# Buffers that TensorE reads are moved to multiples of 128 bytes, and rows of 368 tokens are padded to 384

**Profile.** The page is one execution under the profiler, slowest core; times in us unless marked ns, Lnnn a source line. Parts: engine busy times, 40 slices in busy tenths (PEclk is TensorE's granted clock), DMA queues, the critical chain, the costliest instruction groups (busy, mean ns, idle before and its releaser), DMA issues. The chain is left out here.

```text
span 1958.2 us, 35639 instructions
## 1 busy us (share of the span) xinstructions
PE 1842.1 (94%) x10925; PEld 1616.9 (83%) x10925; DVE 1323.2 (68%) x2679; ACT 1031.9 (53%) x2238; POOL 583.4 (30%) x910
## 2 busy tenths in 40 slices
PE   5999699999999999999999984999949999999997
PEld 4788588888888888888888874988949999999996
DVE  4999577776777776776776763545247777777773
ACT  3444455555555555555565552432136666666663
POOL 2555311111111111111111103211734445444442
PEclk9999799999999999999999986999979999999999
DMA  4345512112112112122122107572768888888884
GB/s 123 125 144 161 160 39 76 53 60 75 42 71 75 46 66 75 37 75 75 37 75 75 37 7 194 171 210 93 140 193 225 230 233 232 232 232 233 232 232 75
DMA packets 145517, 243.17 MB, mean 124 GB/s; under 512 B 43072, under 2 KB 96512, under 8 KB 140352
## 3 DMA queue, kind: packets, MB, share of 16 engines
q1 hardware_dynamic: 125840, 197.86, 32.6%
q0 software_dynamic: 19632, 44.75, 10.7%
HBM read 189.49 MB, written 53.06 MB: 124 GB/s over the span
## 5 line engine op out<-in xcount | busy, mean ns | idle before, releaser
L607 POOL TENSOR_TENSOR rs<-var,aminus_half 128x4 f32<-128x4 f32 (+2 forms) x128 | 154.8, 1209 | 774.5 <-DVE var L937 774.5
L775 PE MATMUL proj_ps<-aw,hn 128*128 (+3 forms) x1146 | 295.8, 398 | 6.2 <-DVE aw L1061 3.5
L775 PE MATMUL proj_ps<-aw,o_t 128*128 (+3 forms) x1152 | 290.5, 401 | 0.0
L775 PEld LDWEIGHTS proj_ps<-aw,o_t 128*128 128x128 f32 (+1 forms) x1152 | 208.0, 185 | 48.2
L1912 PE MATMUL egu_ps<-ext_hi,ew_hi 128*128 128x256 f32 x840 | 240.2, 286 | 6.7 <-DVE ext_lo L1977 5.8
L775 PEld LDWEIGHTS proj_ps<-aw,hn 128*128 128x128 f32 (+1 forms) x1146 | 202.1, 184 | 47.3 <-issue 4.5
L1912 PE MATMUL egu_ps<-ext_lo,ew_hi 128*128 128x256 f32 x840 | 237.7, 283 | 0.0
L1912 PE MATMUL egu_ps<-ext_hi,ew_lo 128*128 128x256 f32 x840 | 237.5, 283 | 0.0
L775 PE MATMUL kv_ps<-aw,hn 128*92 (+1 forms) x1536 | 204.2, 282 | 0.4 <-DVE aw L625 0.4
L775 PEld LDWEIGHTS kv_ps<-aw,hn 128*92 128x92 f32 x1536 | 189.6, 158 | 6.9 <-DVE aw L625 1.1
L1962 DVE TENSOR_TENSOR ew_lo<-eraw,ew_hi 128x896 fp32r<-128x896 f32 x120 | 131.1, 1092 | 80.8 <-ACT ew_hi L1855 80.8
(11 more groups left out here) (228 smaller groups left out, 4200.6 us busy)
## 6 DMA issues: line engine op xcount, KB each, us to landing
hn<-normed_t SPq DMA_DIRECT2D x32, 1472.0 KB, 7.1
eraw<-in_L_ffn_w SPq DMA_DIRECT2D x120, 224.0 KB, 3.0
eraw<-in_L_ffn_w SPq DMA_DIRECT2D x120, 192.0 KB, 3.8
eraw<-in_L_ffn_w SPq DMA_DIRECT2D x90, 256.0 KB, 4.7
sxt<-normed_t SPq DMA_DIRECT2D x8, 1472.0 KB, 8.1
normed_t<-ht POOLq DMA_DIRECT2D x16, 512.0 KB, 4.1
normed_t<-fht SPq DMA_DIRECT2D x16, 512.0 KB, 4.8
xin<-in_x SPq DMA_DIRECT2D x16, 460.0 KB
```

The costliest lines, as they stand in the source:

```text
L607: pool.tensor_tensor(rs[0:R, s, :], var[0:R, s, :], minus_half[0:R, :], ALU.pow)\
L775: mm = pe.matmul(out, lhs, rhs, start=start and n == 0, stop=stop and n == len(pairs) - 1)
```

**Starting point.**

- time, median of 3 runs: 1960.83 us (1957.66 to 1961.42)
- profiled execution: 1960.09 us, span 1958.2 us
- PE busy: 1842.1 us, 94% of the span
- PEld (weight loads) busy: 1616.9 us, 83%
- DVE, ACT, POOL busy: 1323.2, 1031.9, 583.4 us
- PE busy in 250 to 1030 us (attention): 776.52 of 780 us, granted clock 1.00
- PE busy in 1170 to 1370 us (routing, shared part): 170.45 of 200 us, granted clock 0.89
- PE busy in 1370 to 1960 us (mostly experts): 550.28 of 590 us, granted clock 0.97

**Task.**

```python
x = layer_norm(x[:, :368].reshape(128, 23, 1024), g1, b1)
h = layer_norm(x @ W + b, g2, b2)                        # 1024 -> 512
q, k, v = (n(h) @ Wq, n(h) @ Wk, n(h) @ Wv)              # 16 heads, 4 kv heads, 128 each; n = layernorm
h = h + softmax(qk_norm(q) @ qk_norm(k).T / sqrt(128)) @ v @ Wo
xf = n(h)
scores = softmax(xf @ gate_w); sel = top_k(scores + bias, 2)   # 8 experts
h = h + silu(xf @ sw1) * (xf @ sw3) @ sw2                # shared part, hidden 448
h = h + sum over the 2 chosen experts e of silu(s*xf @ w1[e]) * (s*xf @ w3[e]) @ w2[e]
```

**Patch.**

`WIDE` is 384, the next multiple of 32 columns (128 bytes) above 368. Buffers with rows of 368 tokens that TensorE reads get rows of 384, of which the first 368 are used. Small buffers (`turnstile`, `expert_of`, `entry`, `dest`, `none`) are widened, and the buffers of the attention are declared in another order. The arithmetic, the instructions and the waits are the same.

```diff
+WIDE = -(-WT // 32) * 32
-        turnstile = sb("turnstile", [P, 6])
+        turnstile = sb("turnstile", [P, 24])[:, 0:6]
...
-        hn = sb("hn", [P, 2, 2, KC, WT], F32R)
+        hn = sb("hn", [P, 2, 2, KC, WIDE], F32R)[:, :, :, :, 0:WT]
         squares = scratch[:, 0:QW]
         guess = scratch[:, QW:QW + REP * GT]
-        rden = sb("rden", [P, REP * GT])
         o_norm = scratch[:, QW + REP * GT:QW + 2 * REP * GT]
         normed = sb("normed", [P, 2, QW])
+        q_t = sb("q_t", [P, 2, REP, WIDE], F32R)[:, :, :, 0:WT]
+        k_t = sb("k_t", [P, 2, WIDE], F32R)[:, :, 0:WT]
+        v = sb("v", [GT, 2, GPW, HD], F32R)
+        p_hi = sb("p_hi", [GT, 2, WIDE], F32R)[:, :, 0:REP * GT]
+        p_lo = sb("p_lo", [GT, 2, WIDE], F32R)[:, :, 0:REP * GT]
+        o_t = sb("o_t", [P, 2, REP, WIDE], F32R)[:, :, :, 0:WT]
+        ones = sb("ones", [GT, P], F32R)
+        w = sb("aw", [P, 2, 2, KC, WCOLS], F32R)
+        w_hi, w_lo = w[:, :, 0], w[:, :, 1]
+        rden = sb("rden", [P, REP * GT])
+        e = sb("e", [GT, 2, REP * GT])
         ssq = sb("ssq", [P, 4, REP])
         var = sb("var", [P, 4, REP])
         rs = sb("rs", [P, 4, REP])
         minus_half = sb("aminus_half", [P, REP])
-        q_t = sb("q_t", [P, 2, REP, WT], F32R)
-        k_t = sb("k_t", [P, 2, WT], F32R)
-        v = sb("v", [GT, 2, GPW, HD], F32R)
-        e = sb("e", [GT, 2, REP * GT])
-        p_hi = sb("p_hi", [GT, 2, REP * GT], F32R)
-        p_lo = sb("p_lo", [GT, 2, REP * GT], F32R)
-        o_t = sb("o_t", [P, 2, REP, WT], F32R)
         other_seq = sb("other_seq", [GT, GSEQ])
-        ones = sb("ones", [GT, P], F32R)
-        w = sb("aw", [P, 2, 2, KC, WCOLS], F32R)
-        w_hi, w_lo = w[:, :, 0], w[:, :, 1]
...
-                sp.dma_start(hn[:, i, :, :, :].bitcast(F32), normed_t[bass.ds((u % TURNS_HEAD) * 2 + i, 1)]
+                sp.dma_start(hn[:, i, :, :, 0:WT].bitcast(F32), normed_t[bass.ds((u % TURNS_HEAD) * 2 + i, 1)]
...
-        turnstile = sb("fturnstile", [P, 2])
+        turnstile = sb("fturnstile", [P, 24])[:, 0:2]
...
-        xt = sb("sxt", [P, 2, 2, KC, WT], F32R)
+        xt = sb("sxt", [P, 2, 2, KC, WIDE], F32R)[:, :, :, :, 0:WT]
+        hid_hi = sb("hid_hi", [P, MC, WIDE], F32R)[:, :, 0:WT]
+        hid_lo = sb("hid_lo", [P, MC - 1, WIDE], F32R)[:, :, 0:WT]
         gated = sb("gated", [P, 2, WT])
         hidden = sb("hidden", [P, 2, WT])
-        hid_hi = sb("hid_hi", [P, MC, WT], F32R)
-        hid_lo = sb("hid_lo", [P, MC - 1, WT], F32R)
...
-        entry = sb("entry", [P, 2, HALVES, 2], U32)
-        dest = sb("dest", [P, 2, HALVES], U32)
-        none = sb("none", [P, HALVES], U32)
+        entry = sb("entry", [P, 16], U32)[:, 0:4 * HALVES].rearrange("p (a h w) -> p a h w", a=2, h=HALVES)
+        dest = sb("dest", [P, 16], U32)[:, 0:2 * HALVES].rearrange("p (a h) -> p a h", a=2)
+        none = sb("none", [P, 32], U32)[:, 0:HALVES]
...
-        expert_of = ctx.enter_context(nc.sbuf_tensor("expert_of", [1, BLOCKS], U32))
+        expert_of = ctx.enter_context(nc.sbuf_tensor("expert_of", [1, 48], U32))[:, 0:BLOCKS]
```

More of the change, by code:

```diff
@@ L1672, in on_vector @@
             then(dve.tensor_reduce(expert_f[:], passed[:], AX.X, ALU.add))
-            dve.tensor_scalar(expert_of[:], expert_f[0:1, :], float(EXPERTS - 1), None, ALU.min).then_inc(slots_ready, 1)
+            dve.tensor_scalar(expert_of, expert_f[0:1, :], float(EXPERTS - 1), None, ALU.min).then_inc(slots_ready, 1)
             dve.tensor_scalar(turnstile[:, 0:1], turnstile[:, 0:1], 1.0, None, ALU.mult).then_inc(slots_ready, 1)
@@ L1776, in on_gpsimd @@
             pool.memset(turnstile[:], 0.0).then_inc(turnstile_set, 1)
-            pool.memset(none[:], 0).then_inc(turnstile_set, 1)
+            pool.memset(none, 0).then_inc(turnstile_set, 1)
             pool.wait_ge(turnstile_set, 2)
@@ L1804, in keep_destinations @@
                     pool.wait_ge(y_added, 16 * HALVES * (n - 1))
-                pool.tensor_tensor(dest[:, i, :], entry[:, i, :, 0], none[:], ALU.add).then_inc(dest_ready, 1)
+                pool.tensor_tensor(dest[:, i, :], entry[:, i, :, 0], none, ALU.add).then_inc(dest_ready, 1)
             def add_rows(at):
```

**Outcome.** About level: a run takes 0.32% less time than it did.

The changed kernel takes 1952.03 us (median of 7 runs, 1951.36 to 1953.90) against 1957.66 us for the kernel before in the same comparison (7 runs, 1956.57 to 1961.42). The ratio is 0.9968 with a 95% interval of 0.9957 to 0.9980: about 6 us faster.

A forecast was written before the change was run, and what follows sets the result against it. The prediction took TensorE, busy for 94% of the span, as the bound. A gain of 0 to 4 us from better-placed reads against 1 to 3 us more wait for sxt netted about zero: 1960 us, range 1943 to 1969 us.

The forecast's parts named there:

- TensorE sets the pace: Whole kernel: TensorE is busy for 94% of the span, which ends in its expert matmuls; only shorter matmuls can gain.
- Misplaced reads cost at most 2 or 3 ns of some 395: 512-column matmuls of four stages: differently placed operands take 394 to 397 ns, so misplacement costs at most 2 or 3 ns.
- The line drawn through 283 and 395 ns: Straight line from egu's 256 columns to 512 columns: gives 332 ns for 368 columns, where sxt shows 337.
- A gain of 0 to 4 us, against some 1 to 3 us more wait for sxt: 2 ns on 10,925 matmuls is at most 22 us, taken as 0 to 4; cut sxt loads may add 1 to 3.
- The other term: TensorE's wait for sxt, 8.6 us in all before: some 1 to 3 us may be added by the cut loads.
- Padding cuts each load into eight, but hn stays hidden: Loads of hn and sxt become eight stretches per partition; hn lands in 7.1 us, asked for some 29 us ahead.
- The way to a slower end: Cut loads land half as late again, 4 us more on each of eight sxt loads, half exposed: about 1977 us; slower 0.20.

**Why the prediction was right in its range and missed the gain of 6 us.**

It said 1960 us with no net change as the likeliest case, and 1943 to 1969 us as the range. The kernel before took 1957.66 us and the changed one 1952.03 us, ratio 0.9968 (0.9957 to 0.9980): inside the range, but faster, which was given 0.29 against 0.51 for no change. Of the 8 us between 1960 and 1952.03 us, 5.6 us are the gain; the rest is that the kernel before took 1960.83 us in its first three runs and 1957.66 us in all seven. The range was more than four times as wide as the gain, so that the time fell into it says little for the mechanism.

**The main cause.** TensorE runs the attention without pauses (776.5 of 780 us busy between 250 and 1030 us), and its 512-column matmuls came closer together from start to start: those that load hn, the transposed tokens, from 231.2 to 229.1 ns, those that load o_t, the attention's outputs, from 232.9 to 230.2 ns. Over 2304 of them that is 5.5 us (6.4 us with the waits among them), and the attention took 966.4 us for 972.1 us. With the change in the attention alone the kernel took 1952.71 us against 1958.48 us, with an attention of 966.3 us. What shortened the time from start to start is where the streamed operand, the weights aw, lies against the loaded one, and not the multiple of 128 by itself. With aw alone moved on by 128 bytes, hn's products were 232.1 ns apart; with hn, o_t and aw all moved on by 128 bytes they were at 229.1 ns again. The layouts tried, by addresses counted from the declarations, fit one statement: no layout did better than the one with the two operands a multiple of 256 bytes apart.

| streamed minus loaded address, modulo 256 | mean from start to start, ns |
|---|---|
| aw - hn: 0 (changed; o_t moved with aw kept; all moved by 128) | 229.1, 229.8, 229.1 |
| aw - hn: 64 (aw moved by 64) | 231.0 |
| aw - hn: 128 (aw moved by 128; o_t moved by 32 and aw by 128) | 232.1, 232.0 |
| aw - hn: 192 (hn and o_t moved to 64 past a multiple of 128) | 232.6 |
| aw - o_t: 0 (changed; all moved by 128) | 230.2, 229.1 |
| aw - o_t: 64 (hn and o_t moved to 64 past a multiple of 128; aw moved by 64) | 230.3, 230.3 |
| aw - o_t: 96, 128, 224 (o_t moved by 32 and aw by 128; aw moved by 128; o_t moved by 32 with aw kept) | 233.0, 232.0, 233.0 |
| aw - hn: 0, 64, 128, 192 from row to row (rows of 368; before) | 231.5, 231.2 |
| aw - o_t: the same four with rows of 368; 32, 96, 160, 224 before | 232.3, 232.9 |
| experts' down products (ehid_lo loaded), ew2 - ehid: 160 (before), 0 (changed) | 233.7, 228.0 |
| shared part's down products: 0, 64, 128, 192 from row to row (before), 0 (changed) | 232.0, 229.2 |
| token stage's products: 64 (before), 0 (changed) | 229.7, 229.1 |

In the kernel with the change in the attention alone, the shared part and the token stage keep their addresses of before, and there they stay at 232.2 and 229.7 ns.

No run moved an operand by 256 bytes alone. But in the changed kernel aw lies 262 times 256 bytes behind hn, and ew2_hi 241 times 256 bytes ahead of ehid_hi, an even and an odd multiple, and both groups have a median of 227 ns; so a period of 512 does not fit. Why 64 bytes cost nothing for o_t, 0.6 ns in the token stage and some 2 ns for hn, is open.

**"TensorE sets the pace": right in the attention, not in the experts.** In the experts the down products came from 233.7 to 228.0 ns, and two blocks still took 32.73 us after 32.76 us. With the change in the experts alone the kernel took 1958.67 us against 1958.48 us. The pause at the end of a block grew by about what the matmuls lost, 0.11 us.

**"Misplaced reads cost at most 2 or 3 ns of some 395": it held where it paid, in part by luck.** In the attention the gain was 2.1 and 2.7 ns, but the experts' down products gained 5.7 ns, twice the bound. The bound came from comparing groups in different places and took the shared down product (394 ns) as the well-placed one. There the base of the hidden tokens lay at a multiple of 128, but their rows were 368 tokens of 4 bytes, 1472 bytes, so every second row was 64 bytes off; with padded rows the group fell to 391 ns. No group of the kernel before showed a matmul at its best, so a comparison between them could not show the cost. The line drawn through 283 and 395 ns gave 332 ns for sxt's 368 columns where 337 stood, which is 5 ns and not 2 or 3.

**"A gain of 0 to 4 us, against some 1 to 3 us more wait for sxt": the step that missed.** The 2 ns were spread over all 10,925 matmuls and then cut down, as groups that look alike differ by as much. Yet the matmuls of 256 columns gained nothing (the experts' up products 119.9 ns before and after, though their offset went from 96 to 0, and the key and value products 119.3 and 120.0 ns). The gain fell to the 3,804 of 512 columns, of which 2,304 stand in the stage that TensorE bounds: 2.1 and 2.7 ns on these are the 5.5 us. The other term was 0.1 us in place of 1 to 3 us, as TensorE waited 8.7 us for sxt after 8.6 us.

**"Padding cuts each load into eight, but hn stays hidden": right.** hn landed in 7.2 us after 7.1 us, sxt in 8.0 us after 8.1 us. The way to a slower end, eight sxt loads 4 us later each, did not come about.

The Trainium skill, in TensorE: Matmul & The Clock Gate, section Back-to-back issue gap, gives 216 ns for 512 columns between matmuls in isolation at the full clock, and says that in a real kernel the weight load and the matmul set the gap together, at about 131 ns for 512 columns. The shortest steady time from start to start here is 227 ns, at a granted clock of 1.00 and with a load for every product: longer than both figures, and the measurement decides. That both operations have a part in it fits the runs here: moving hn and o_t alone changes hn's gap (229.1 to 232.6 ns), and so does moving aw alone (to 231.0 and 232.1 ns).

**What to carry to other kernels.**

Where TensorE runs back to back with a load for each matmul of 512 columns, put loaded and streamed operand a multiple of 256 bytes apart, rows included (pad the rows). In the attention and the experts here it was worth 1% to 2.5% of the time from one such matmul's start to the next, and nothing at 256 columns. In the experts, where TensorE then waited longer at the end of each block, it gave no time. Judge such a change by the time between starts in the trace, where 1 ns shows, and only then by the time, where 0.1% is lost in the spread. And compare a placement with the same group in a run of its own: groups of one kernel that look alike may all be misplaced.

**What was not expected of the hardware.**

- The time from start to start is even only in the good placement. In the changed kernel the hn products of the first query tile start 227 ns apart almost throughout; before, the same instructions stood 226 to 236 ns apart, each the same to 1 ns in most of the 30 rounds of the loop (329 of 360 cases). It is a fixed pattern of the program and its addresses, not noise.
- Tiles of 112 loaded columns do not settle at 227 ns: the third query tile has 231.7 ns on average in the changed kernel and 231.0 ns before. hn's gain is all in its tiles of 128 loaded columns, from 231.2 to 227.3 ns in the first and from 231.3 to 228.3 ns in the second.
- Eight times as many packets for the same 1,472 KB changed the median landing by 0.1 us.
